# Scaled spectra as a product with a scale laid out by quadrant, on VectorE and GpSimd

### What is the reference?

```python
def reference(x, ...):                    # x: (8, 32, 512, 512) float32
    x = x + L0_conv(gn(x), coeff_real, coeff_imag, proj)
    x = x + L1_conv(gn(x), w1_real, w1_imag, w2_real, w2_imag)
    return x

def gn(v, G=16, eps=1e-5):                # groups of two channels
    g = v.reshape(B, G, C // G, H, W)
    m, s = mean(g, axis=(2, 3, 4)), var(g, axis=(2, 3, 4))
    return ((g - m) / sqrt(s + eps)).reshape(v.shape)

def L0_conv(x, coeff_real, coeff_imag, proj):      # 32 x 32 modes
    Wc = einsum('or,rijc->oijc', proj, coeff_real) + 1j * einsum('or,rijc->oijc', proj, coeff_imag)
    out_ft[:, :, :32, :32] = einsum('bcij,oijc->boij', rfftn(x)[:, :, :32, :32], Wc)
    return irfftn(out_ft, s=(512, 512))

def L1_conv(x, w1_real, w1_imag, w2_real, w2_imag):  # 12 low and 12 high rows of modes
    lo = einsum('bixy,ioxy->boxy', rfft2(x)[:, :, :12, :12], w1_real + 1j * w1_imag)
    hi = einsum('bixy,ioxy->boxy', rfft2(x)[:, :, -12:, :12], w2_real + 1j * w2_imag)
    out_ft[:, :, :12, :12], out_ft[:, :, -12:, :12] = lo, hi
    return irfft2(out_ft, s=(512, 512))
```

### Which lines change?

`mrs` holds the scale laid out by quadrant (the scale times the block mask), and one product with it writes both a quadrant's values and the zeros of the others, over all 128 partitions; the memset of `xbd` is gone. VectorE does this for block 0, part 0 (`first_scaled`), GpSimd for the 15 others, ScalarE for none. The variance takes one instruction less. TensorE forms x's own spectra in two halves, one ahead of the first mix, one after the second unit; the own energies move after the unit pair that follows. The second layer's weights come in eight transfers, each of every second row.

```diff
@@ -297,12 +298,16 @@
         def w0_at(b, f):
             return W_WIDTH * RING[unit_of(b, f)] + K0 * C * (b % 2)
 
-        def xt_of(q, b, f):
-
-            return view(xt, 8 * (RE - f) + b, [[32, 4], [128, 8], [8, 2]], 32, 32 * q)
-
-        def xbd_of(q, b, f):
-            return view(xbd, 512 * (b % 2) + 256 * f + 2 * q, [[64, 4], [8, 8], [1, 2]], 32, 32 * q)
+        def xt_of(b, f, ri):
+
+            return view(xt, 8 * (RE - f + ri) + b, [[32, 4], [128, 8], [0, 4]])
+
+        def xbd_of(b, f, ri):
+            return view(xbd, 512 * (b % 2) + 256 * f + ri, [[64, 4], [8, 8], [2, 4]])
+
+        def by_quadrant():
+
+            return view(mrs, 0, [[0, 4], [0, 8], [1, 4]])
 
         s_soon = sem("s_soon")
         s_const = sem("s_const")
@@ -407,9 +413,16 @@
                     eng.dma_start(dst, part).then_inc(s_w0[u], 16)
 
         def load_w1(eng, arrays):
-            for arr in arrays:
-                src = (w1_re, w1_im, w2_re, w2_im)[arr]
-                eng.dma_start(w1_of(32 * arr, 32, [[1, W1_WIDTH]]), src.rearrange("c o x y -> c (o x y)")).then_inc(s_w1, 16)
+
+            row = xres[:].ap[0][0]
+            for n in range(2):
+                for arr in arrays:
+                    src = (w1_re, w1_im, w2_re, w2_im)[arr]
+                    dst = bass.AP(tensor=xres[:].tensor, offset=row * (32 * arr + n) + W1_AT,
+                                  ap=[[2 * row, 16], [1, W1_WIDTH]])
+                    part = bass.AP(tensor=src.tensor, offset=src.offset + n * W1_WIDTH,
+                                   ap=[[2 * W1_WIDTH, 16], [1, W1_WIDTH]])
+                    eng.dma_start(dst, part).then_inc(s_w1, 16)
 
         @block.sync
         def _(sp):
@@ -565,13 +578,15 @@
                 nc.tensor.matmul(t0[:, MEAN:MEAN + 1], dc_wide, con("mean"), start=True, stop=True)\
                     .then_inc(s_mom, 1)
 
-            def own_spectra():
-                pe.wait_ge(s_spec, 3)
-                for k in range(8):
+            def own_spectra(half):
+                if half == 0:
+                    pe.wait_ge(s_spec, 3)
+                for k in range(4 * half, 4 * half + 4):
                     nc.tensor.matmul(sx[:, 64 * k:64 * k + 64], spec[:, P * k:P * k + P], con("pick"),
                                      start=(k == 0), stop=False, skip_group_check=True)
-                nc.tensor.matmul(sx[0:32, 0:1], spec[:, 0:C], con("pick_dc"), start=False, stop=False,
-                                 skip_group_check=True).then_inc(s_xsel, 1)
+                if half:
+                    nc.tensor.matmul(sx[0:32, 0:1], spec[:, 0:C], con("pick_dc"), start=False, stop=False,
+                                     skip_group_check=True).then_inc(s_xsel, 1)
 
             def own_input1():
                 nc.tensor.matmul(lin[:, 0:K1 * C], con("own1"), spec[:, 0:K1 * C], start=True, stop=False,
@@ -585,8 +600,10 @@
 
             def mix(b, f):
                 v = mixed(b, f) - 1
-                pe.wait_ge(s_xbd, 2 * (v + 1))
-                pe.wait_ge(s_xbdp, 2 * (v + 1))
+                if v == 0:
+                    pe.wait_ge(s_xbd, 2)
+                else:
+                    pe.wait_ge(s_xbdp, 2 * v)
                 if f == 0 and b >= 4:
                     pe.wait_ge(s_turned, b - 3)
                 pe.wait_ge(s_tr, v + 1)
@@ -711,6 +728,7 @@
             col_transform(NP - 1)
             moments()
             take(2)
+            own_spectra(0)
             for g in range(NB // 2):
                 for f in range(2):
                     if (g, f) == (3, 1):
@@ -719,12 +737,13 @@
                         totals(0)
                     for b in (2 * g, 2 * g + 1):
                         mix(b, f)
-                    if (g, f) == (0, 0):
-                        own_spectra()
+                    if (g, f) == (0, 1):
+                        own_spectra(1)
                     elif (g, f) != (3, 1):
                         keep_busy(2 if (g, f) == (3, 0) else 1)
                 if g == 0:
                     own_input1()
+                if g == 1:
                     own_energy()
                 if g == 2:
                     pe.wait_ge(s_ym, 8)
@@ -737,7 +756,7 @@
             added_input1(1)
             inverse_input0(1)
             inverse_input0(2)
-            pe.wait_ge(s_w1, 4 * 16)
+            pe.wait_ge(s_w1, 8 * 16)
             pe.wait_ge(s_prod, 2)
             for yq in range(3):
                 layer1(yq)
@@ -799,12 +818,6 @@
                 at, n = 2 * K0 * TAKES[g], 2 * K0 * (TAKES[g + 1] - TAKES[g])
                 copy(view(spec, at // K0, [[1, n // K0], [C, K0]]),
                      view(taken[g], 0, [[K0, n // K0], [1, K0]])).then_inc(s_spec, 1)
-
-            def scale_x(b, f):
-
-                for q in range(2):
-                    act_in, act_out = xt_of(q, b, f), xbd_of(q, b, f)
-                    copy(act_out, act_in, sv[32 * q:32 * q + 32, 7:8]).then_inc(s_xbd, 1)
 
             def projections():
                 act.wait_ge(s_turned_proj, 1)
@@ -861,18 +874,9 @@
             copy_halves(s)
             copy_spectra(1)
             copy_spectra(2)
-            act.wait_ge(s_rs, 3)
-            act.wait_ge(s_xt, 1)
-            for f in range(2):
-                for b in range(2):
-                    scale_x(b, f)
             act.wait_ge(s_xsel, 1)
             energy(0, 0, NB).then_inc(s_ex, 1)
             for g in range(1, NB // 2):
-                for f in range(2):
-                    for b in (2 * g, 2 * g + 1):
-                        act.wait_ge(s_mix, mixed(b - 2, f))
-                        scale_x(b, f)
                 products(2 * g - 2)
                 products(2 * g - 1)
             act.wait_ge(s_sx, 2)
@@ -955,11 +959,22 @@
                 nc.vector.tensor_copy(sv[:, 0:2], t0[:, EX2:EX2 + 2]).then_inc(s_var, 1)
                 dve.wait_ge(s_var, 1)
                 nc.vector.tensor_tensor(sv[:, 2:3], sv[:, 1:2], sv[:, 1:2], ALU.mult).then_inc(s_var, 1)
-                nc.vector.tensor_scalar(sv[:, 3:4], sv[:, 0:1], EPS, None, ALU.add).then_inc(s_var, 1)
+                dve.wait_ge(s_var, 2)
+                nc.vector.scalar_tensor_tensor(sv[:, 4:5], sv[:, 0:1], EPS, sv[:, 2:3], ALU.add, ALU.subtract)\
+                    .then_inc(s_var, 1)
                 dve.wait_ge(s_var, 3)
-                nc.vector.tensor_tensor(sv[:, 4:5], sv[:, 3:4], sv[:, 2:3], ALU.subtract).then_inc(s_var, 1)
-                dve.wait_ge(s_var, 4)
                 nc.vector.tensor_scalar(sv[:, 5:6], sv[:, 4:5], EPS, None, ALU.max).then_inc(s_var, 1)
+
+            def first_scaled():
+
+                dve.wait_ge(s_rs, 2)
+                nc.vector.tensor_scalar(mrs[:, :], con("block"), sv[:, 7:8], None, ALU.mult).then_inc(s_mrs, 1)
+                dve.wait_ge(s_mrs, 1)
+                dve.wait_ge(s_xt, 1)
+                dve.wait_ge(s_take, 3)
+                for ri in range(2):
+                    nc.vector.tensor_tensor(xbd_of(0, 0, ri), xt_of(0, 0, ri), by_quadrant(), ALU.mult)\
+                        .then_inc(s_xbd, 1)
 
             def spectra_by_channel():
                 dve.wait_ge(s_spec, 3)
@@ -996,6 +1011,7 @@
             turn_w0(0, (1,))
             variance()
             spectra_by_channel()
+            first_scaled()
             turn_w0(1)
             turn_w0(2)
             turn_w0(3)
@@ -1057,21 +1073,19 @@
             nc.gpsimd.memset(expo[:, :], -0.5).then_inc(s_rs, 1)
 
             def scale_x(b, f):
-                for q in range(2, 4):
-                    nc.gpsimd.tensor_scalar(xbd_of(q, b, f), xt_of(q, b, f), sv[32 * q:32 * q + 32, 7:8], None,
-                                            ALU.mult).then_inc(s_xbdp, 1)
+                for ri in range(2):
+                    nc.gpsimd.tensor_tensor(xbd_of(b, f, ri), xt_of(b, f, ri), by_quadrant(), ALU.mult)\
+                        .then_inc(s_xbdp, 1)
 
             pool.wait_ge(s_rs, 1)
-            pool.wait_ge(s_var, 5)
+            pool.wait_ge(s_var, 4)
             nc.gpsimd.tensor_tensor(sv[:, 7:8], sv[:, 5:6], expo[:, :], ALU.pow).then_inc(s_rs, 1)
             pool.wait_ge(s_take, 3)
             pool.wait_ge(s_wide, 2)
-            nc.gpsimd.memset(xbd[:, :], 0.0).then_inc(s_rs, 1)
-            pool.wait_ge(s_rs, 3)
+            pool.wait_ge(s_mrs, 1)
             pool.wait_ge(s_xt, 1)
-            for f in range(2):
-                for b in range(2):
-                    scale_x(b, f)
+            for b, f in ((1, 0), (0, 1), (1, 1)):
+                scale_x(b, f)
             for g in range(1, NB // 2):
                 for f in range(2):
                     for b in (2 * g, 2 * g + 1):
@@ -1079,13 +1093,13 @@
                         scale_x(b, f)
                 if g == 2:
                     pool.wait_ge(s_ym, 2)
-                    pool.wait_ge(s_xbdp, 8 * (g + 1))
+                    pool.wait_ge(s_xbdp, 8 * (g + 1) - 2)
```

(4 more changed lines are left out.)

### What did one profiled run look like?

One profiled execution on the slowest core, in us unless ns is written; L12 is line 12 of the kernel. 1 busy time (PEld: TensorE's weight loads), 2 busy tenths in 40 slices (PEclk: granted clock), 3 DMA queues, 4 the chain that ended last, 5 costly groups with the idle time before them and its releaser, 6 DMA issues.

```text
span 299.1 us, 3850 instructions; the slowest of 8 cores (293.3 to 299.1 us)
## 1 busy us (share of the span) xinstructions
PE 235.9 (79%) x1394; PEld 124.6 (42%) x1394; DVE 173.0 (58%) x272; ACT 100.6 (34%) x213; POOL 19.5 (7%) x43
## 2 busy tenths in 40 slices
PE   0369969988998889599888999999997999982000
PEld 0113424433544336475564545545554455441000
DVE  0314433344333473996424699999997999994000
ACT  1333745575467622549423121121121211210000
POOL 0000000000000000667400000000000000000000
PEclk9988979999999999759957999999999999997555
DMA  6999999999999999879999999999999999999993
GB/s 162 297 346 346 324 349 344 337 339 347 339 346 314 326 282 325 245 184 230 238 265 321 333 327 262 317 355 323 283 347 397 345 353 344 344 352 357 349 370 145
DMA packets 14210, 93.56 MB, mean 313 GB/s; under 512 B 2288, under 2 KB 2416, under 8 KB 3568
## 3 DMA queue, kind: packets, MB, share of 16 engines
q1 hardware_dynamic: 9296, 59.77, 64.1%
q10 hardware_dynamic: 4896, 33.56, 32.1%
HBM read 59.76 MB, written 33.55 MB: 312 GB/s over the span
## 4 chain that ended last, share of the span: by engine, by line
DMA 23%; PE 18%; DVE 18%; issue 17%; SPq 12%; ACT 2%; ACTq 0%; DVEq 0%
DMA xres<-in_x_dram 23%; DVE xres L1044 15%; SPq L423 11%; PE pa L539 3%; PE pa L471 3%; PE pb L597 2%; DVE gs L1036 2%; PE m L571 1%; PE m L597 1%; PE pb L636 1%; PE pb L523 1%; ACT gs L756 1%; PE t L625 1%; DVE const L1044 1%; PE pa L636 1%
## 5 line engine op out<-in xcount | busy, mean ns | idle before, releaser
L471 PE MATMUL pa<-xres,const 128*64 128x512 f32 x256 | 67.9, 648 | 23.2 <-DMA xres<-in_x_dram 23.2
L922 DVE SCALAR_TENSOR_TENSOR junk_d<-xres 128x1024 bf16<-128x1024 f32 x34 | 41.7, 1225 | 71.0 <-DMA xres<-in_x_dram 70.3
L756 ACT ACTIVATE gs<-pb 128x512 fp32r<-128x512 f32 x32 | 19.4, 608 | 85.1 <-PE m L690 30.9
L471 PEld LDWEIGHTS pa<-xres,const 128*64 128x64 f32 x256 | 18.1, 146 | 49.7 <-issue 49.3
L675 PE MATMUL pb<-spec,zall 112*32 112x512 f32 x256 | 35.7, 631 | 0.7 <-issue 0.7
L765 ACT ACTIVATE junk_a<-xres 128x1024 bf16<-128x1024 f32 x30 | 31.6, 1054 | 7.1 <-DMA xres<-in_x_dram 6.6
L1044 DVE TENSOR_TENSOR xres<-t,xres 128x512 f32<-128x512 f32 x42 | 26.9, 682 | 1.2 <-PE t L690 0.9
L1044 DVE TENSOR_TENSOR xres<-m,xres 128x512 f32<-128x512 f32 x42 | 26.9, 682 | 0.3
L1044 DVE TENSOR_TENSOR xres<-pa,xres 128x512 f32<-128x512 f32 x40 | 25.6, 682 | 0.3
L1036 DVE TENSOR_TENSOR gs<-pb,gs 64x512 fp32r<-64x512 f32 x32 | 22.2, 695 | 4.5 <-ACT gs L756 3.6
L974 DVE STREAM_TRANSPOSE xres<-xres 128x1024 f32<-128x1024 f32 x16 | 18.7, 1215 | 5.7 <-DMA xres<-n_L_conv_coeff_imag_dram 3.2
(11 more groups left out here) (129 smaller groups left out, 210.3 us busy)
## 6 DMA issues: line engine op xcount, KB each, us to landing
xres<-in_x_dram SPq DMA_DIRECT2D x43, 1024.0 KB, 32.1
out_dram<-xres ACTq DMA_DIRECT2D x29, 1024.0 KB, 29.5
xres<-n_L_conv_coeff_real_dram SPq DMA_DIRECT2D x24, 128.0 KB, 15.5
xres<-n_L_conv_coeff_imag_dram SPq DMA_DIRECT2D x16, 128.0 KB, 16.1
xres<-n_L_conv_coeff_imag_dram SPq DMA_DIRECT2D x8, 256.0 KB, 5.2
out_dram<-xres ACTq DMA_DIRECT2D x4, 512.0 KB, 8.2
xres<-in_L_conv_w_real_dram SPq DMA_DIRECT2D x2, 576.0 KB, 8.8
xres<-in_L_conv_w_imag_dram SPq DMA_DIRECT2D x2, 576.0 KB, 13.3
```

Of the source, the lines that this page charges most:

```text
L471: return nc.tensor.matmul(fa[s % 2][64 * i:64 * i + 64, :], con("row_dft", 64 * j, 64), xres[:, at:at + W], start=(j == 0), stop=(j == NJ ...
L756: return nc.scalar.activation(dst, src, ACT.Copy, scale=scale)
L922: nc.vector.scalar_tensor_tensor(junk_d[:, :].bitcast(BF16), xs, 1.0, xs, ALU.mult, ALU.mult, accum_out=sq[:, col:col + 1]).then_inc(s_sqd, 1)
```

### How long did it take before?

| | |
|---|---|
| time, median of 3 runs | 300.6 us (299.76 to 300.79) |
| the profiled execution's own time | 301.22 us |
| span of its slowest core | 299.1 us (cores 293.3 to 299.1) |
| granted clock of that core, mean | 0.912 |
| TensorE products busy | 235.9 us (79%) |
| VectorE busy | 173.0 us (58%) |
| ScalarE busy | 100.6 us (34%) |
| GpSimd busy | 19.5 us (7%) |
| moved by DMA | 93.56 MB, mean 313 GB/s |

### What was expected?

The serial stretch before the final store drain was taken to bound the kernel. 123.5 us start + 24.3 GpSimd + 0.5 + 0.7 + 0.45 gave 149.5 us, 0.4 earlier; forecast 300.2 us, no measurable change, range 297.4 to 303.4.

### What happened to the run time?

The edit saved 0.7% of the run time.

The changed kernel takes 298.47 us (median, 296.32 to 300.58) where the kernel before takes 300.6 us: a ratio of 0.993, 95% interval [0.991, 0.9951], so 0.7% faster. Times are medians, and the ratio is estimated from the runs outside a second, slower state of the chip, so it need not be the quotient of the two medians.

A forecast was written before the change was run, and what follows sets the result against it.

The forecast's parts named there:

- a drain of stores: Kernel's end: after 280 us only transfers run; the serial stretch before starts this, and an earlier start returns at most one for one.
- GpSimd's cost per product, 0.81 us: Scaling products on GpSimd: 3.4 ns an element gives 0.72 us for 128 elements, about 0.81 with the gap.
- GpSimd paces the mixes: First layer's mixes: 30 GpSimd products, 24.3 us from 123.5 us, set their pace; waits for added spectra and energies hide underneath.
- The first mixes come forward by one to three microseconds: Start of mixing: lighter scaling, no 0.94 us memset and half of own_spectra moved into a wait bring it one to three us forward.
- The second layer's weights, counted as nothing: Loads of these weights: asked for about a microsecond earlier and in more pieces, with no gain counted.
- they land three microseconds ahead of use: Second layer's weights: they landed some three us before their use, so an earlier request was counted as nothing.
- The rival: GpSimd's two-operand product costs 0.95 us, not 0.81; last mix 4 us later, time 304 us; slower was given 0.34.

### Why the prediction missed the gain

**Main cause.** The gain of 0.7% (298.47 us where before is 300.6) comes in about equal parts from the new scaling and from the own spectra in halves. With the new scaling alone the kernel took 299.59 us beside 300.89 for the kernel before, timed again with it (ratio 0.9959 [0.9925, 0.9992]); with the halves alone 299.56 us (0.9959 [0.9925, 0.9993]); with both, and the transfers as before, 298.84 us (0.9918 [0.9884, 0.9953]). Both shorten the serial stretch from the transposed spectra to the first addition to x: in the mean of eight cores it fell from 45.69 us to 42.84, by 1.8 us with the scaling alone and 1.9 with the halves alone. Those are traces of one execution each, and in them 1.0 and 0.6 us of that lie behind the last turned product, where chance has a part (below). The rest up to the core's end moved little (130.4 us before, 129.3 after). The intervals of the single parts are 0.7% wide; the spans of all eight cores in all runs are steadier. Their mean was 295.8 us before, 294.7 with the scaling alone, 294.2 with the halves alone and 293.0 with both (transfers as before): 1.1 and 1.6 us singly, 2.8 together, so the two parts add up and neither is the whole.

**What bounds the kernel.** The prediction had the end as a drain of stores, and the change worth what it brings the drain's start forward, at most one for one. Right as far as shown: a mean lead of 2.85 us at the first addition stands beside 2.1 us of time. The exchange is loose, though: with both parts and the old transfers the traced execution led by only 1.5 us there, beside 2.05 us of time, and with the second layer's weights asked for one unit later it led by 3.5 us, beside 1.1.

**GpSimd's cost per product, 0.81 us.** Wrong, and the step that failed first. It was a slope between an operation of 2 elements (0.295 us) and one of 64 (0.505 us), carried on to 128. The product of 128 elements a partition took 0.400 us, 0.377 us from start to start, less than the old scaling of 64. The two kinds of operation differ in more than their count (one input or two, runs of two elements or four, 32 partitions or 128), and a line through two of another kind gave twice the cost. The Trainium skill's page "GPSIMD Engine Reference", section 3.1, gives about 2.6 cycles an element for an elementwise operation of two inputs; as an estimate from that page at its 1.2 GHz, 128 elements are 0.28 us, with a fixed part on top, and the 0.400 us do not contradict it. The same section has about 1.8 cycles an element as the best case of a tight loop, an estimate of 0.10 us for 64 elements; the old scaling's 0.503 us lies far above it.

**GpSimd paces the mixes.** Wrong, as it follows from the cost. 30 products at 0.38 us are 11 us, not 24, and in the changed kernel's slowest core GpSimd waited 4.6 us for TensorE to free buffers (2.4 + 2.2). What paces the last mixes is the arrival of the first layer's weights. The chain of waits of the changed kernel shows it on core 6 (start, us, what: a transfer of these weights, then VectorE's transpose of them):

```profile
129.76 10.33 DMA xres<-n_L_conv_coeff_real_dram
140.09 0.02 issue
140.11 0.04 DVE xres L989
```

VectorE waited for the last unit's weights on all eight cores in both kernels (1.3 to 2.5 us before, 0.8 to 1.4 after). In the changed kernel the last product was turned 1.3 us after their transpose ended on five of eight cores, so nothing else held it up; before, that was so on two, and on the others up to 3.3 us passed. Of 3.8 us of lead at the third unit (a unit is the products of two blocks for one part), 1.9 are left at the last turned product. The loads of the second layer's weights run beside those of the first layer's last unit: with these asked for one unit later the last block was transposed 1.6 us sooner (20.80 us after the transpose of the spectra, 22.44 in the changed kernel) and the last product turned 1.1 us sooner. So these loads account for part of the loss; where the rest of it comes from, no run isolates. The time did not gain by it (ratio to before 0.9955 [0.9925, 0.9986]).

**The first mixes come forward by one to three microseconds.** Right in kind, wrong in size at both ends: 0.68 us at the first mix, less than forecast, and 3.8 us at the third unit, more. The term that the prediction does not have is TensorE's clock. It fell to 0.50 (1.2 GHz) in both kernels, before the first mix: between 0.6 us before and 1.7 us after the start of the spectra's transpose in the kernel before, between 1.9 before and 1.5 after in the changed one. What the change moved is its return. Before, TensorE waited 3.0 us for the scaled spectra, and the granted clock stood at 0.50 until 10.3 to 13.0 us after the start of the transpose, core by core; the own spectra took 3.68 us in it, on all eight cores. With the first half in that wait, and a filler behind the first unit, it was back at 1.00 (2.4 GHz) after 4.9 to 7.6 us, and the second half took 1.10 us. It holds for more than the traced executions: the mean granted clock of all cores and runs was 0.919 before, 0.923 with the scaling alone, 0.932 with the halves alone and 0.930 in the changed kernel. That it is the clock and not only the moved work is shown by a run with the own spectra whole and a filler ahead of the first mix: the same own spectra took 2.00 us on the three cores where the filler reached up to the first mix, and 3.68 us on the five where a wait of 0.8 us was left. The Trainium skill's page "TensorE: Matmul & The Clock Gate", part 1, says in general that the throttled state is the default and that activity releases it, at a point that varies from run to run. The split between the cores of one run agrees with that. Which of the two does more for the clock in the changed kernel, the half ahead or the filler behind the first unit, no run isolates, but the cores differ in a way that speaks for the filler behind: on one core of the changed kernel (1.10 us of work ahead of the first mix, then a wait of 0.81 us) the clock was back after 4.9 us, and on the five cores with 1.12 or 1.13 us of filler ahead and a wait of 0.8 us, but the own spectra whole behind the first unit, only after 11.5 to 12.3 us.

**Behind the last mix.** Not in the prediction at all. The way from the last turned product to the first addition took 15.2 to 15.5 us on cores where the clock stayed at 2.4 GHz and nothing was waited for, and 17.9 to 18.2 us on those where it fell at once to 1.2 GHz. The mean went from 17.41 us to 16.46 with the change, a third of the 2.85 us; with both parts and the old transfers it was 17.58 us, at no cost in the time (298.84 us beside 300.89), so in one execution this third is as much chance as effect. What in the order of work decides whether the clock falls there is open: no run here isolates it. A lead at the third unit is no help in it: in the run with the filler, cores with 4 us of lead there reached the first addition no sooner than those without (43.2 and 43.0 us).

**The second layer's weights, counted as nothing.** Right for the eight transfers: with four the ratio is 0.9918 and with eight 0.993, each inside the other's interval, and with the own spectra whole 0.9959 and 0.9956. Between these last two the mean span of all cores and runs did fall, from 294.7 to 294.0 us, but that of the slowest core, which sets the time, did not (297.4 and 297.3). The shift was larger than forecast: on the slowest core they were asked for 4.2 us sooner after the transpose of the spectra (13.8 us, 18.0 before), not one. The reason given, that they land three microseconds ahead of use (2.4 on that core), no longer holds once the mixes are sooner: in the changed kernel TensorE waited 1.2 to 1.4 us for them on three of eight cores (0.7 us on one core before).

**The time.** 300.2 us and no measurable change was forecast; 298.47 us and a gain came, inside the range. That is no support for the mechanism: the range of 3 us to either side holds this gain and its absence, and the path that the sum followed, 24 us of GpSimd, did not exist. The main error is one price taken too high, which hid a gain; the clock, which the sum left out, was the other. The rival, GpSimd at 0.95 us and 304 us, is refuted by the 0.400 us.

### What carries over to other kernels?

Price an operation from a row of its own form; a slope through another form's counts can miss by a factor of two, and one product that writes values and zeros over all partitions can cost less than several narrow scalings and a memset. Real work moved into a wait of TensorE can pay twice, once for leaving the path and once if the clock of what follows comes back sooner; look at what then stands behind the next piece of work too, since a filler in the wait alone did it on three cores of eight. After such a gain look at once for the next thing that arrives in time only because the rest was late: here half of the lead was gone by the time the last weights had come.

### What did the runs show of the hardware?

- GpSimd multiplied two inputs of 128x128 elements in 0.400 us, VectorE in 0.285 to 0.292 us, while GpSimd scaled 32x64 elements, in runs of two, in 0.503 us.
- TensorE's granted clock fell to 0.50 between 1.9 us before and 2.1 us after the start of the spectra's transpose, in every kernel here and on every core. With the own spectra whole behind the first unit it stayed there until 9.9 to 13.2 us after that start (the kernel before, and the changed one with the own spectra put back), though from the first mix (1.9 to 2.6 us) on TensorE was busy nearly all that time, first with products of 64 and 128 columns and at the end with a filler. A filler that ended 0.8 us ahead of the first mix did not change this; on the three cores where it reached up to it, the clock was back before 4 us. With half of the own spectra ahead and a filler of 512 columns behind the first unit it was back after 4.9 to 7.6 us on all eight cores, whether a wait was left or not.
- The same program, in one execution, kept the full clock behind the last mix on some cores and lost it on others, 15.3 us against 18.1 us for the same work; means over all cores were needed to read any of these traces.
- Eight transfers of 288 KB and four of 576 KB for the same bytes gave the same time, though each landed sooner.
